# Row maxima split into a rounded part and the rest by GpSimd before the transposition, both transposed at once and copied out of PSUM by ScalarE

## The chip, the cores and the metric

The kernel runs on one core of a Trainium2 chip. The metric is the device time of one execution in microseconds, given as the median of several runs; a profile of one further execution shows where it goes. Engines are named TensorE (PE; its weight loads PEld), VectorE (DVE), ScalarE (ACT), GpSimd (POOL) and SyncE (SP, which only issues transfers).

## The reference

One layer on x of 2 x 1024 tokens by 512 channels, in float32: half a feed-forward, attention with 32 heads of 16 channels, half a feed-forward again.

```python
x = x + 0.5 * _L0_ffn_ref(_layernorm(x, axis=-1), ...)
x = x + _L0_attn_ref(_layernorm(x, axis=-1), wq, wk, wv, wo)
x = x + 0.5 * _L0_ffn_ref(_layernorm(x, axis=-1), ...)
...
scores = jnp.einsum('bqhd,bkhd->bhqk', xq, xk) * scale
scores = jnp.where(causal[None, None], scores, NEG_INF)
probs = jax.nn.softmax(scores.astype(jnp.float32), axis=-1)
```

The softmax needs the maximum of each row of scores. The change concerns how these maxima get to the place where they are subtracted.

## The kernel before, in words

The program is written out by hand for each engine, and semaphores order the engines. `SCHEDULE` is a list of positions that all engines walk through in the same order: `alone` (projections and feed-forward by themselves), `pre` (one unit of the first quads' maxima, then projection work beside it), `first`, and 192 `step`s of attention. Four heads make a quad (16 quads), and a quad has 12 steps (`NS`): steps 0 to 3 for the first half of its 1024 queries, 4 to 11 for the second. In a step TensorE computes the scores of the next step against keys (`pst`), some units of maxima for a later quad, and the product of probabilities and values (`po`).

The maxima are computed ahead, in `UNITS`. For a unit `max` TensorE multiplies queries with keys into a score buffer `psc` (three buffers in the steps, of which one is a bank of `fb`; two before), and VectorE reduces it to a column of `mx[0]` (queries of the first half) or `by_half`; after a quad's last unit VectorE joins the two halves of `by_half` into `mx[1]` (line 1169). The next quad's units follow at once. A unit `turnmax` (below: a turn) transposes `mx[half]`, 128x128, on TensorE into a score buffer (line 1497). There are 32 turns, two to a quad. `n == 15` and `n == 4` in `score_units` put them some units behind the maxima that they need: the turn of half 0 comes four units after the last maximum with `i < HQ`, the turn of half 1 four units into the next quad. In the steps a turn falls into the second part of step 1 (half 0) and step 9 (half 1); the last one, of quad 15, falls into step 8 of quad 14 with no units of a next quad in between. The two turns of quad 0 stand at `pre` positions, beside the projections.

After a turn VectorE splits the 16 rows in PSUM into a rounded part `mh` (float32r, negated) and the rest `ml` (function `split`, lines 1179 and 1182); a score buffer is free again when `mx_ok` counts that. SyncE then moves each of the two in two transfers into rows `DEEP` and `DEEP + 1` of the queries `qs` (`put_max`). The keys have ones in these rows, so that TensorE's score product subtracts the maximum.

GpSimd's program has, in order of positions: the rotation of keys and queries after the projection (`work`, four operations of 128x512 for each pair: lines 940, 941 and twice 946), which waits for VectorE's products (`f_free`) and for ScalarE's rounded copies (`rh_ok`); at `first`, the fill with ones of the third set of keys (line 890); and in the steps only DMA issues: `queries` (six issues for each half of a quad), `store_o`, `load_v`. The work of a `pre` position's items is done by GpSimd, ScalarE and VectorE one position later (`waiting`). The queries of quad 2 are issued at step 0 of quad 0 (twelve issues).

## Time and profile before

| | |
|---|---|
| time, median of 3 runs | 1537.84 us (1537.14 to 1539.9) |
| the profiled execution's own time | 1541.96 us |
| its span, first to last instruction | 1540.2 us |
| TensorE busy | 1438.0 us, 93% of the span |
| VectorE busy | 812.4 us, 53% |
| ScalarE busy | 510.5 us, 33% |
| GpSimd busy | 414.8 us, 27% |
| mean granted TensorE clock | 0.972 |

Busy shares are means over stages with different limits; the attention steps run from about 627 to 1095 us, the `pre` positions from about 529 to 627. A granted clock of 1.0 is 2.4 GHz, 0.5 is 1.2 GHz. A row of the trace in order of time gives start and duration in us; "[0.27 <-PE ...]" is the idle time of that engine just before the row and the instruction that ended it.

### The profile page before, as it was taken

How to read it: one execution, taken by the hardware profiler on the slowest of the kernel's cores; microseconds unless marked ns; L12 is line 12 of the kernel's file. 1: busy time of each engine (PE TensorE's matmuls, PEld its weight loads, DVE VectorE, ACT ScalarE, POOL GpSimd, SP SyncE). 2: the span in 40 equal slices, each digit the busy share in tenths (PEclk: the TensorE clock that was granted, in tenths of full speed). 3: DMA queues.
4: the chain of work that ended last, by engine and by line, in shares of the span. 5: the costliest groups of instructions: out<-in, count | busy, mean ns of one | idle time of the engine just before them, and what ended most of it. 6: DMA issues, size and time to landing. Idle time of an engine off the chain costs nothing.

```text
span 1540.2 us, 23290 instructions
## 1 busy us (share of the span) xinstructions
PE 1438.0 (93%) x9220; PEld 1010.4 (66%) x9220; DVE 812.4 (53%) x1424; ACT 510.5 (33%) x769; POOL 414.8 (27%) x490
## 2 busy tenths in 40 slices
PE   5899999979999998999999999999999998599999
PEld 4677778758878766454454454444587886488887
DVE  6664344532433474588888888885342232333222
ACT  3442221111111010466666666666311111011111
POOL 3431113653113242622222222231221122011111
PEclk9999999989999999799999999999999999799999
DMA  7247876758576565624334354331155675454653
GB/s 273 113 164 275 326 290 234 253 194 274 191 224 239 199 229 181 196 73 101 81 78 96 84 136 96 82 81 57 73 202 211 247 245 191 164 191 164 246 191 137
DMA packets 78395, 272.76 MB, mean 177 GB/s; under 512 B 14608, under 2 KB 26576, under 8 KB 56528
## 3 DMA queue, kind: packets, MB, share of 16 engines
q1 hardware_dynamic: 68304, 245.83, 46.4%
q0 software_dynamic: 9984, 25.44, 6.5%
q8 instruction: 75, 1.23, 0.3%
q14 instruction: 32, 0.26, 0.1%
HBM read 206.21 MB, written 64.49 MB: 176 GB/s over the span
## 4 chain that ended last, share of the span: by engine, by line
PE 80%; DMA 6%; ACT 5%; DVE 4%; issue 3%; SPq 1%; POOL 1%; ACTq 0%; DVEq 0%; POOLq 0%
PE fb L1357 52%; PE po L1553 9%; PE psc L1512 6%; DMA slot<-slots_scratch 4%; ACT probs L1303 3%; PE fb L1537 3%; PE pst L1537 3%; PE fb L1512 2%; PE fb L1478 1%; PE fb L1402 1%; PE psc L1478 1%; DMA out<-y 1%; DVE max_half L1166 1%; PE pst L1478 1%; PE psc L1497 1%
## 5 line engine op out<-in xcount | busy, mean ns | idle before, releaser
L1357 PE MATMUL fb<-xh,slot 128*128 128x512 f32 (+1 forms) x1664 | 534.5, 396 | 23.1 <-DMA slot<-slots_scratch 18.2
L1357 PEld LDWEIGHTS fb<-xh,slot 128*128 128x128 f32 (+1 forms) x1664 | 311.6, 187 | 97.3 <-DMA slot<-slots_scratch 20.1
L1357 PE MATMUL fb<-xl,slot 128*128 128x512 f32 (+1 forms) x832 | 326.3, 392 | 0.0
L935 POOL TENSOR_TENSOR gs<-gb,gs 128x512 fp32r<-128x512 f32 (+1 forms) x88 | 113.4, 1289 | 539.5 <-ACT gs L1278 539.4
L1357 PE MATMUL fb<-slot,gs 128*128 128x512 f32 (+1 forms) x1020 | 242.7, 395 | 5.4 <-DMA slot<-slots_scratch 5.4
L1357 PEld LDWEIGHTS fb<-slot,gs 128*128 128x128 f32 (+1 forms) x1020 | 190.5, 189 | 50.4 <-issue 10.5
L1166 DVE TENSOR_REDUCE max_half<-psc 128x1 f32<-128x512 f32 (+3 forms) x313 | 197.9, 656 | 42.9 <-PE psc L1512 22.3
L1303 ACT ACTIVATE probs<-pst 128x1024 f32<-128x1024 f32 x192 | 156.3, 814 | 160.8 <-PE pst L1478 120.5
L1253 ACT ACTIVATE th<-fb 128x512 f32<-128x512 f32 (+1 forms) x88 | 52.5, 596 | 438.9 <-PE fb L1357 437.0
L1357 PEld LDWEIGHTS fb<-xl,slot 128*128 128x128 f32 (+1 forms) x832 | 156.0, 188 | 33.1
L1085 DVE SCALAR_TENSOR_TENSOR ub<-th,fb 128x512 f32<-128x512 f32 (+1 forms) x88 | 60.4, 687 | 211.4 <-ACT th L1253 211.4
L1553 PE MATMUL po<-probs,vq 128*17 128x512 f32 (+3 forms) x1536 | 167.4, 509 | 0.1
L1303 ACT ACTIVATE probs<-fb 128x1024 f32<-128x1024 f32 x192 | 155.8, 811 | 0.1
L1104 DVE SCALAR_TENSOR_TENSOR y<-fb,y 128x512 f32<-128x512 f32 x96 | 66.1, 691 | 141.8 <-PE fb L1357 136.1
L1512 PE MATMUL psc<-ks,qs 48*128 48x512 f32 (+3 forms) x355 | 119.8, 437 | 2.3 <-DVE max_half L1166 1.2
L1094 DVE TENSOR_TENSOR gb<-ub,fb 128x512 f32<-128x512 f32 (+1 forms) x88 | 60.4, 687 | 108.1 <-PE fb L1357 108.0
L1357 PE MATMUL fb<-slot,xh 128*128 128x512 f32 x256 | 84.9, 414 | 18.7 <-issue 16.3
L1512 PEld LDWEIGHTS psc<-ks,qs 48*128 48x128 f32 x355 | 56.1, 191 | 70.1 <-issue 54.0
L1166 DVE TENSOR_REDUCE max_half<-fb 128x1 f32<-128x512 f32 (+2 forms) x135 | 84.4, 625 | 20.2 <-PE psc L1478 16.5
L1166 DVE TENSOR_REDUCE rowmax<-psc 128x1 f32<-128x384 f32 (+3 forms) x122 | 70.1, 592 | 40.2 <-PE psc L1478 20.9
L1278 ACT ACTIVATE gs<-gb 128x512 fp32r<-128x512 f32 (+1 forms) x88 | 55.2, 627 | 66.4 <-DVE gb L1094 66.4
L905 POOL DMA_DIRECT2D qs<-qh_scratch x88 | 44.4, 510 | 106.4 <-PE fb L1478 105.8
(109 smaller groups left out, 1696.4 us busy)
## 6 DMA issues: line engine op xcount, KB each, us to landing
slot<-slots_scratch SPq DMA_DIRECT2D x143, 1024.0 KB, 5.5
slots_scratch<-slot SPq DMA_DIRECT2D x17, 1024.0 KB, 3.9
slots_scratch<-stage SPq DMA_DIRECT2D x8, 1024.0 KB, 6.6
o_scratch<-osb POOLq DMA_DIRECT2D x32, 256.0 KB, 3.5
ks<-kh_scratch SPq DMA_DIRECT2D x44, 128.0 KB, 5.1
qs<-qh_scratch POOLq DMA_DIRECT2D x88, 64.0 KB, 2.5
v_scratch<-va SPq DMA_DIRECT2D x16, 272.0 KB, 2.1
vq<-v_scratch POOLq DMA_DIRECT2D x16, 272.0 KB, 7.1
```

The costliest lines, as they stand in the source:

```text
L935: nc.gpsimd.tensor_tensor(g[0:n, 1, :], gb[k % 2][0:n, :], g[0:n, 0, :].bitcast(F32), ALU.subtract).then_inc(gl_ok, 1)
L1085: nc.vector.scalar_tensor_tensor(out=ub[k % 2][0:r, :], in0=th[k % 2][0:r, :], scalar=1.0, in1=bank(u)[0:r, :], op0=ALU.add, op1=ALU.mult) ...
L1094: nc.vector.tensor_tensor(gb[k % 2][0:r, :], ub[k % 2][0:r, :], bank(u)[0:r, :], ALU.mult).then_inc(f_free, 1)
L1104: nc.vector.scalar_tensor_tensor(out=y[c % 2][:, t, :], in0=bank(u)[:, :], scalar=0.25, in1=y[c % 2][:, t, :], op0=ALU.mult, op1=ALU.add). ...
L1166: nc.vector.tensor_reduce(to, scores, AX.X, ALU.max).then_inc(mx_ok, 1)
L1253: nc.scalar.activation(th[k % 2][0:r, :], bank(u)[0:r, :], ACT.Tanh, scale=0.5).then_inc(th_ok, 1)
L1278: nc.scalar.activation(gs[G_FIRST[u] % GR][0:r, 0, :], gb[k % 2][0:r, :], ACT.Copy).then_inc(gh_ok, 1)
L1303: nc.scalar.activation(pr[g % 2][:, 2 * pair:2 * pair + 2, 0:width], pst[pair][:, :, 0:width], ACT.Exp, scale=SCALE).then_inc(ex_ok, 1)
L1357: last = nc.tensor.matmul(bank, w, x, start=i == 0, stop=i == len(pairs) - 1)
L1512: last[x] = nc.tensor.matmul(outs[x][:, n, :], qs[q % RINGQ][at, i // HQ, p, i % HQ * P:(i % HQ + 1) * P], ks[q % RINGQ][at, p, half * HAL ...
L1537: last = nc.tensor.matmul(pst[pair][:, x, 0:width], ks[q % RINGQ][at, pair, j * P:(j + 1) * P], qs[q % RINGQ][at, half, pair, HALF - width ...
L1553: last = nc.tensor.matmul(po[32 * h:32 * h + ONES, q0 - half * HALF:HALF], vq[q % 2][:, j, h, :], pr[g % 2][:, h, 0:width], start=j == 0, ...
```

## The change

GpSimd makes the two parts before the turn, out of `mx[half]` in SBUF: a multiplication by 1.0 that rounds, then a subtraction. Both parts stand side by side in `mparts[half]` (32 used columns of 128), and one turn transposes both. ScalarE copies the 32 rows out of PSUM with scale -1 into `mt`, from where SyncE moves them with the same four transfers. TensorE waits ahead of a turn for GpSimd's second operation (`low_ok`), and ahead of the next use of the buffer for ScalarE (`turned_ok`). VectorE's two instructions are gone, as is its wait for the cleared maxima. GpSimd's splits are issued at the position of their turn, ahead of that position's `queries` and of its rotation.

```diff
 TURN = [[UNITS.index(("turnmax", q, half)) for half in range(2)] for q in range(QUADS)]
+REDUCED = [sum(v[0] == "max" for v in UNITS[:u + 1]) for u in range(len(UNITS))]
 BEFORE_TURN = [max(n for n, v in enumerate(UNITS) if v[0] == "max" and v[1] == q) for q in range(QUADS)]
...
 SCHEDULE = schedule()
+def turns_of(kind, what, parts=(0, 1)):
+    events_of = [what] if kind == "pre" else [u for i in parts for u in OF_STEP[what][i]] if kind == "step" else []
+    return [u for u in events_of if UNITS[u][0] == "turnmax"]
 AT = {}
...
         rstd = [sb(f"rstd{i}", [P, CT], F32) for i in range(2)]
-        mx = [sb(f"rowmax{i}", [P, P], F32) for i in range(2)]
+        mx = [sb(f"rowmax{i}", [P, 4 * HQ], F32) for i in range(2)]
+        mparts = [sb(f"max_parts{i}", [P, P], F32) for i in range(2)]
         by_half = [sb(f"max_half{i}", [P, 4 * HQ], F32) for i in range(2)]
-        mh = [[sb(f"mh{i}{s}", [4 * HQ, P], F32R) for s in range(2)] for i in range(2)]
-        ml = [[sb(f"ml{i}{s}", [4 * HQ, P], F32R) for s in range(2)] for i in range(2)]
+        mt = [[sb(f"max_turned{i}{s}", [8 * HQ, P], F32R) for s in range(2)] for i in range(2)]
         edge = [sb(f"edge{i}", [P, ROWS], BF16) for i in range(2)]
...
         v_in = [sem(f"v_in{i}") for i in range(2)]
-        sc_ok, mx_ok, mxb_ok, mstep = sem("sc_ok"), sem("mx_ok"), sem("mxb_ok"), sem("mstep")
+        sc_ok, mx_ok, mxb_ok = sem("sc_ok"), sem("mx_ok"), sem("mxb_ok")
+        high_ok, low_ok, turned_ok = sem("high_ok"), sem("low_ok"), sem("turned_ok")
         m_in = [sem(f"m_in{i}") for i in range(2)]
...
                 def put_max(q, half):
-                    sp.wait_ge(mx_ok, TURN[q][half] + 1)
-                    for n, m in enumerate((mh[half], ml[half])):
+                    sp.wait_ge(turned_ok, 2 * q + half + 1)
+                    for n in range(2):
                         for x in range(2):
...
                             sp.dma_start(qs[q % RINGQ][to:to + 1, half, :, :].rearrange("o p t -> o (p t)").bitcast(F32),
-                                         m[q % 2][x * 2 * HQ:(x + 1) * 2 * HQ, :].bitcast(F32)).then_inc(m_in[half], 16)
+                                         mt[half][q % 2][(2 * n + x) * 2 * HQ:(2 * n + x + 1) * 2 * HQ, :].bitcast(F32)
+                                         ).then_inc(m_in[half], 16)
...
+                def split(u):
+                    _, q, half = UNITS[u]
+                    if half == 1:
+                        pool.wait_ge(mxb_ok, q + 1)
+                    else:
+                        pool.wait_ge(mx_ok, max(REDUCED[n] for n in range(u) if UNITS[n][0] == "max" and UNITS[n][2] < HQ))
+                    if q > 0:
+                        pool.wait_ge(sc_ok, TURN[q - 1][half] + 1)
+                    high, low = [mparts[half][:, i * 4 * HQ:(i + 1) * 4 * HQ] for i in range(2)]
+                    nc.gpsimd.tensor_scalar(high.bitcast(F32R), mx[half][:, :], 1.0, None, ALU.mult).then_inc(high_ok, 1)
+                    pool.wait_ge(high_ok, 2 * q + half + 1)
+                    nc.gpsimd.tensor_tensor(low.bitcast(F32R), mx[half][:, :], high, ALU.subtract).then_inc(low_ok, 1)
                 def store_o(q, half):
...
                             load_v(q)
+                    for u in turns_of(kind, what):
+                        split(u)
                     for job in QUERIES.get(pos, ()):
...
                             for i in range(2):
-                                pool.memset(mx[i][:, :], 0.0).then_inc(mclear, 1)
+                                pool.memset(mparts[i][:, :], 0.0).then_inc(mclear, 1)
                             pool.wait_ge(mclear, 2)
...
-                splits = [0]
                 def event(u):
-                    if UNITS[u][0] == "turnmax":
-                        split(u)
-                    else:
+                    if UNITS[u][0] == "max":
                         reduce(u)
...
                     dve.wait_ge(sc_ok, u + 1)
-                    to = mx[0][:, 0:4 * HQ] if i < HQ else by_half[half][:, :]
+                    to = mx[0][:, :] if i < HQ else by_half[half][:, :]
                     to = to.rearrange("p (x h i) -> p x h i", x=2, h=2)[:, x, ps_[0]:ps_[0] + len(ps_), i % HQ]
...
                     if u == BEFORE_TURN[q]:
-                        dve.wait_ge(mx_ok, u + 1)
-                        nc.vector.tensor_tensor(mx[1][:, 0:4 * HQ], by_half[0][:, :], by_half[1][:, :],
+                        dve.wait_ge(mx_ok, REDUCED[u])
+                        nc.vector.tensor_tensor(mx[1][:, :], by_half[0][:, :], by_half[1][:, :],
                                                 ALU.max).then_inc(mxb_ok, 1)
-                def split(u):
-                    _, q, half = UNITS[u]
-                    dve.wait_ge(sc_ok, u + 1)
-                    if q >= 2:
-                        dve.wait_ge(m_in[half], 64 * (q - 1))
-                    turned = psc[SCORE_BUFFER[u]][0:4 * HQ, 0:P]
-                    high, low = mh[half][q % 2], ml[half][q % 2]
-                    nc.vector.tensor_scalar(high[:, :], turned, -1.0, None, ALU.mult).then_inc(mstep, 1)
-                    splits[0] += 1
-                    dve.wait_ge(mstep, splits[0])
-                    nc.vector.scalar_tensor_tensor(out=low[:, :], in0=turned, scalar=-1.0,
-                                                   in1=high[:, :].bitcast(F32), op0=ALU.mult,
-                                                   op1=ALU.subtract).then_inc(mx_ok, 1)
...
                 waiting = []
-                cleared = False
                 for kind, what, items in SCHEDULE:
...
                     if kind == "pre":
-                        if not cleared:
-                            dve.wait_ge(mclear, 2)
-                            cleared = True
                         event(what)
...
+                def turned(u):
+                    _, q, half = UNITS[u]
+                    act.wait_ge(sc_ok, u + 1)
+                    if q >= 2:
+                        act.wait_ge(m_in[half], 64 * (q - 1))
+                    nc.scalar.activation(mt[half][q % 2][:, :], psc[SCORE_BUFFER[u]][0:8 * HQ, 0:P], ACT.Copy,
+                                         scale=-1.0).then_inc(turned_ok, 1)
                 def output(q, half):
...
                     flush(2 if kind == "first" else 1)
+                    for u in turns_of(kind, what, (0,)):
+                        turned(u)
                     if kind == "step" and what % NS in (HQ - 1, NS - 1):
                         output(what // NS, 0 if what % NS == HQ - 1 else 1)
+                    if kind == "step":
+                        for u in turns_of(kind, what, (1,)):
+                            turned(u)
...
                         pe.wait_ge(ex_ok, 2 * STEPS)
-                        pe.wait_ge(mx_ok, len(UNITS))
+                        pe.wait_ge(mx_ok, REDUCED[-1])
+                        pe.wait_ge(turned_ok, 2 * QUADS)
                     if what == "prep":
...
                     if SCORE_BEFORE[u] is not None:
-                        pe.wait_ge(mx_ok, SCORE_BEFORE[u] + 1)
+                        old = SCORE_BEFORE[u]
+                        if UNITS[old][0] == "turnmax":
+                            pe.wait_ge(turned_ok, 2 * UNITS[old][1] + UNITS[old][2] + 1)
+                        else:
+                            pe.wait_ge(mx_ok, REDUCED[old])
...
                     free_scores(u)
-                    if half == 1:
-                        pe.wait_ge(mxb_ok, q + 1)
-                    else:
-                        pe.wait_ge(mx_ok, max(n for n in range(u) if UNITS[n][0] == "max" and UNITS[n][2] < HQ) + 1)
-                    nc.tensor.transpose(psc[SCORE_BUFFER[u]][:, 0:P], mx[half][:, :], ident[:, :]).then_inc(sc_ok, 1)
+                    pe.wait_ge(low_ok, 2 * q + half + 1)
+                    nc.tensor.transpose(psc[SCORE_BUFFER[u]][:, 0:P], mparts[half][:, :], ident[:, :]).then_inc(sc_ok, 1)
```

GpSimd's program around the first turn (quad 0, half 0), before. Four rows make one rotation (`th` and `ub` are the two halves, `gs` the low parts):

```order
L940 TENSOR_TENSOR th<-th,gb 128x512 [waits f_free]
L941 TENSOR_TENSOR ub<-ub,gb 128x512
L946 TENSOR_TENSOR gs<-th,gs 128x512 [waits rh_ok,rope_ok]
L946 TENSOR_TENSOR gs<-ub,gs 128x512 [waits rh_ok,rope_ok]
L940 TENSOR_TENSOR th<-th,gb 128x512 [waits f_free]
```

and with the change:

```order
L965 TENSOR_TENSOR th<-th,gb 128x512 [waits f_free]
L966 TENSOR_TENSOR ub<-ub,gb 128x512
L971 TENSOR_TENSOR gs<-th,gs 128x512 [waits rh_ok,rope_ok]
L971 TENSOR_TENSOR gs<-ub,gs 128x512 [waits rh_ok,rope_ok]
L939 TENSOR_SCALAR max_parts<-rowmax 128x16 [waits mx_ok]
L941 TENSOR_TENSOR max_parts<-rowmax,max_parts 128x16 [waits high_ok]
L965 TENSOR_TENSOR th<-th,gb 128x512 [waits f_free]
```

The split stands behind the whole of one rotation and ahead of the next.

TensorE's program at the same turn, before (the turn is the row with `rowmax`):

```order
L1512 MATMUL psc<-ks,qs 128x512 [waits mx_ok,q_in0,k_in0]
L1512 MATMUL psc<-ks,qs 128x512 [waits mx_ok]
L1402 MATMUL fb<-ident,xn 128x128 [waits norm_ok,f_free]
L1402 MATMUL fb<-ident,xn 128x128 x3
L1497 MATMUL psc<-ident,rowmax 128x128 [waits mx_ok]
L1357 MATMUL fb<-xh,slot 128x512 [waits f_free]
```

and with the change:

```order
L1533 MATMUL psc<-ks,qs 128x512 [waits mx_ok,q_in0,k_in0]
L1533 MATMUL psc<-ks,qs 128x512 [waits mx_ok]
L1422 MATMUL fb<-ident,xn 128x128 [waits norm_ok,f_free]
L1422 MATMUL fb<-ident,xn 128x128 x3
L1518 MATMUL psc<-ident,max_parts 128x128 [waits low_ok,mx_ok]
L1376 MATMUL fb<-xh,slot 128x512 [waits f_free]
```

The order is the same; the turn reads `max_parts` and waits for `low_ok` besides the buffer's release.

GpSimd's program around the third turn (quad 1, half 0), from the fill with ones on, before:

```order
L890 MEMSET xl 32x2048 [waits rl_ok,f_ok]
L890 MEMSET xl 32x2048
L905 DMA xh<-qh_scratch 16x2x512 [waits ones_ok]
L905 DMA xh<-qh_scratch 16x2x512 x3
L905 DMA xh<-ql_scratch 16x2x512 x2
L905 DMA xh<-qh_scratch 16x2x512 [waits ones_ok]
L905 DMA xh<-qh_scratch 16x2x512 x3
L905 DMA xh<-ql_scratch 16x2x512 x2
L920 DMA o_scratch<-osb 128x512 [waits o_ok]
```

and with the change:

```order
L901 MEMSET xl 32x2048 [waits rl_ok,f_ok]
L901 MEMSET xl 32x2048
L916 DMA xh<-qh_scratch 16x2x512 [waits ones_ok]
L916 DMA xh<-qh_scratch 16x2x512 x3
L916 DMA xh<-ql_scratch 16x2x512 x2
L916 DMA xh<-qh_scratch 16x2x512 [waits ones_ok]
L916 DMA xh<-qh_scratch 16x2x512 x3
L916 DMA xh<-ql_scratch 16x2x512 x2
L939 TENSOR_SCALAR max_parts<-rowmax 128x16 [waits sc_ok,mx_ok]
L941 TENSOR_TENSOR max_parts<-rowmax,max_parts 128x16 [waits high_ok]
L945 DMA o_scratch<-osb 128x512 [waits o_ok]
```

The split of that turn stands behind the two fills and the twelve DMA issues of quad 2's queries.

## Rows read from the trace of the kernel before

**Rows 1.** Busy us by engine in a stretch of the attention stage, granted clock (PEclk), DMA.

```profile
560.00:1065.00 505.00, 484.43 (x4778) 252.55 (x4776) 400.23 (x729) 290.81 (x399) 150.85 (x237) 0.96 0.42 109
```

**Rows 2.** Waits, 560 to 1065 us: who for whom, us in total, times, longest.

```profile
PEld psc L1512 <- DVE max_half L1166: 19.1, 46, 0.5
...
PEld psc L1497 <- DVE max_half L1166: 10.2, 15, 1.3
```

**Rows 3.** Instructions in order of time, TensorE: six of the turns.

```profile
553.40 0.33 PE L1497 MATMUL psc<-ident,rowmax 128*128 128x128 f32 x1 [0.19 <-DVE max_half L1166]
...
602.50 0.27 PE L1497 MATMUL psc<-ident,rowmax 128*128 128x128 f32 x1
...
636.87 0.48 PE L1497 MATMUL psc<-ident,rowmax 128*128 128x128 f32 x1
...
840.68 0.33 PE L1497 MATMUL psc<-ident,rowmax 128*128 128x128 f32 x1
...
860.21 0.33 PE L1497 MATMUL psc<-ident,rowmax 128*128 128x128 f32 x1
...
1065.52 0.30 PE L1497 MATMUL fb<-ident,rowmax 128*128 128x128 f32 x1 [0.68 <-DVE rowmax L1169]
```

**Rows 4.** Instructions in order of time, VectorE, around three turns.

```profile
837.92 0.68 DVE L1166 TENSOR_REDUCE rowmax<-fb 128x1 f32<-128x512 f32 x1
...
841.98 0.43 DVE L1166 TENSOR_REDUCE max_half<-fb 128x2 f32<-128x256 f32 x1 [0.27 <-PE psc L1478]
...
858.23 0.17 DVE L1169 TENSOR_TENSOR rowmax<-max_half 128x16 f32<-128x16 f32 x1
...
1065.20 0.17 DVE L1169 TENSOR_TENSOR rowmax<-max_half 128x16 f32<-128x16 f32 x1
```

**Rows 5.** Groups by line, VectorE: the split (busy us, mean ns).

```profile
L1182 DVE SCALAR_TENSOR_TENSOR ml<-psc,mh 16x128 fp32r<-16x128 f32 x31 | 8.6, 278 | 1.1
...
L1179 DVE TENSOR_SCALAR mh<-psc 16x128 fp32r<-16x128 f32 x31 | 8.3, 269 | 1.1 <-PE psc L1497 1.1
```

**Rows 6.** Groups by line, GpSimd: three operations (busy us, mean ns, idle before).

```profile
L935 POOL TENSOR_TENSOR gs<-gb,gs 128x512 fp32r<-128x512 f32 (+1 forms) x88 | 113.4, 1289 | 539.5 <-ACT gs L1278 539.4
...
L956 POOL TENSOR_TENSOR on<-on,sm 128x1024 f32<-128x1024 f32 x8 | 19.0, 2386 | 0.1
...
L951 POOL TENSOR_TENSOR rstd<-var,minus_half 128x4 f32<-128x4 f32 x12 | 12.2, 1019 | 104.4 <-DVE var L1059 104.4
```

**Rows 7.** Instructions in order of time, GpSimd, ahead of four of the turns.

```profile
556.50 1.27 POOL L946 TENSOR_TENSOR gs<-ub,gs 128x512 fp32r<-128x512 f32 x1
...
606.00 1.27 POOL L946 TENSOR_TENSOR gs<-ub,gs 128x512 fp32r<-128x512 f32 x1
...
643.02 1.00 POOL L905 DMA_DIRECT2D xh<-ql_scratch  x2
...
837.67 0.92 POOL L914 DMA_DIRECT2D vq<-v_scratch  x1
```

**Rows 8.** Instructions in order of time, ScalarE, after a steady turn.

```profile
841.38 0.39 ACT L1303 ACTIVATE probs<-pst 128x256 f32<-128x256 f32 x1 [1.37 <-PE pst L1478]
```

**Rows 9.** Chain of work that ended last, by time: start us, us, what.

```profile
602.77 2.76 PE fb L1357 x12
...
605.54 5.06 DMA slot<-slots_scratch
...
610.65 5.49 PE fb L1357 x12
```

**Rows 10.** Busy us in two stretches, columns as in the first group.

```profile
610.00:613.00 3.00, 2.35 (x6) 1.87 (x7) 0.00 (x0) 0.85 (x2) 3.00 (x3) 0.50 0.89 321
...
629.00:646.00 17.00, 16.05 (x109) 7.30 (x109) 7.75 (x14) 10.16 (x15) 15.57 (x22) 0.53 0.74 171
```

**Rows 11.** Instructions that write the row maxima: ns min/median/max.

```profile
L1169 DVE TENSOR_TENSOR rowmax<-max_half x16: 174/175/1914, 594.1 to 1065.2; 128x16 f32<-128x16 f32 x16
```

## The prediction

> **What bounds the kernel now.** I read the stretch of busy times over the attention stage first. From 560 to 1065 us TensorE is busy 484 of 505 us and VectorE 400 [rows 1]: TensorE sets the pace, and VectorE has a fifth of its time free. The list of waits shows what VectorE costs TensorE: weight loads waited 19.1 us for maxima in 46 small pieces and 10.2 us ahead of turns [rows 2]. A load's wait is not yet TensorE's: at the two steady turns I looked at, 840.68 and 860.21, the row of the turn itself shows no idle time [rows 3].
>
> Then I read one quad (steps 0 to 11) instruction by instruction. Its turns stand in step 1 (half 0) and step 9 (half 1). The maximum behind the split of half 0 starts at 841.98, released by TensorE after VectorE idled 0.27 us [rows 4]. So the split lies in VectorE's slack.
>
> **What is removed.** 32 times two VectorE instructions, 269 + 278 ns [rows 5], 17.5 us in all. They delay nothing that TensorE waits for: the maxima ahead of them were done before them, and the one behind waits for TensorE. Gain 0; the upper bound is in the third rival.
>
> **What a split costs on GpSimd.** No row has a GpSimd product or difference on 128x16. The two sizes of its elementwise operation, 1289 ns at 512 columns and 2386 at 1024 [rows 6], give 2.14 ns a column and 0.19 us beside, so 0.23 us each and 0.45 for both. With 0.1 us for the second one's wait on the first (estimate) a split is 0.55 us. To this comes 0.15 us from its end to the turn, which is what passes between the end of VectorE's joined maximum at 1065.37 and the turn at 1065.52 [rows 3, 4]. The bounds are nothing, and 1.02 us an operation, GpSimd's price for 128x4 [rows 6], which is a power and not a product; I take 0.55, since the split is of the kind of the first two rows.
>
> A rule speaks against the move: the rows show 0.55 us for the pair on VectorE [rows 5], and the Trainium skill, "GPSIMD Engine Reference", in its opening section, says that VectorE is roughly twice as fast for ordinary elementwise arithmetic. By that rule the pair would take 1.1 us on GpSimd, an estimate from that page; no run here shows it. The sum below would then grow by 0.55 us at each of four places, 2.2 us.
>
> **The steady turns: hidden.** Half 0 needs the maxima that end at 837.92 + 0.68 = 838.60 [rows 4]. GpSimd issues the load of vq until 837.67 + 0.92 = 838.59 [rows 7], so it is just free; the split ends at 839.2, and TensorE comes to the turn at 840.68 [rows 3]: 1.3 us to spare after the hop. For half 1 VectorE's joined maximum ends at 858.40 [rows 4], the split at 859.0, and the turn is at 860.21: 1.0 us to spare. Nothing in GpSimd's queue stands before it there that isn't long issued. ScalarE's copy of 32x128 takes at most the 0.39 us of its 128x256 exponential, and ScalarE idles 1.37 us ahead of that exponential [rows 8]; the turn ends at 841.01, the copy at 841.4, when the exponential starts. Cost 0 for 28 turns.
>
> **The four other turns: GpSimd's queue.** A split waits in the order of GpSimd's program, and the changed order puts other work ahead of it.
> - First turn (quad 0, half 0). Ahead stands a whole rotation of four operations, which follows two late products of VectorE and ends at 556.50 + 1.27 = 557.77 [rows 7]. With 0.55 + 0.15 the turn starts at 558.5, where it started at 553.40 [rows 3]: 5.1 us. TensorE's projections are queued behind it.
> - Second turn (quad 0, half 1). Again a rotation, which ends at 606.00 + 1.27 = 607.27 [rows 7]: turn at 608.0 against 602.50 [rows 3], 5.5 us. The 5.06 us that TensorE waits soon after for weights [rows 9] don't swallow this: that transfer starts when the twelve products behind the turn (602.77 to 605.53) are done, so it moves with them.
> - Third turn (quad 1, half 0, step 1). Ahead stand the fills with ones and the twelve DMA issues of the third quad's queries, the last of which ends at 644.02 [rows 7]. Turn at 644.7 against 636.87 [rows 3]: 7.85 us. The issues don't wait for TensorE's steps, so they don't move away with it.
> - Last turn (quad 15, half 1). No later maxima stand between the joined maximum and the turn, and TensorE already idles for it (0.68 us [rows 3]). The split is inserted whole: 0.55 and a hop to GpSimd, 0.65 us.
>
> Stalls: 5.1 + 5.5 + 7.85 + 0.65 = 19.1 us.
>
> **The clock.** After the wait of 5.06 us for weights the twelve products took 5.49 us instead of 2.76 [rows 9], at a granted clock of 0.50 (1.2 GHz) in 610 to 613 [rows 10]. The first two stalls are as long as that wait, and behind each stand twelve such products: 2.7 us each, 5.4. The third falls where the granted clock is 0.53 from 629 to 646 already [rows 10]: 0, with 3 us either way, as the low stretch may end sooner or later than now.
>
> Sum: 19.1 + 5.4 = 24.5 us. The profiled execution took 1541.96 us (span 1540.2 and 1.8 around it), 4.1 above the median of the runs, so I expect it at 1566.5 and the median at 1537.84 + 24.5 = **1562 us**.
>
> **Rivals.**
> 1. The stalls come, but part is given back. No half clock behind the first two: +19.1, 1557. A low stretch of now falls away besides (2.7), or the second stall is swallowed by the weight transfer, with its clock (24.5 - 8.2): +16.3, 1554. For it: VectorE and GpSimd catch up while TensorE stands. Against: that transfer depends on TensorE's own products.
> 2. Every turn is late. At 1.02 us an operation a split is 2.15 us; steady half 0 then comes 0.2 us late (14 times), half 1 0.5 us (14 times), 10 us in all, and the four other places 1.6 us more each, 6.4: 1579. It decides above some 0.8 us an operation. A variant: VectorE's joined maximum took 1914 ns once instead of 175 [rows 11]; if GpSimd's operations and VectorE's so block each other at each split (1.7 us more), 28 turns would be 0.4 to 0.7 us late, 15 us, 1577. Against the variant: one of 16 shows it, and around the splits VectorE has reductions out of PSUM. The Trainium skill, "SBUF — State Buffer", section "Who interferes with whom", states an exclusive lock on ports that the two engines share, taken by VectorE with two inputs in SBUF but never by a reduction on trn2. The one long joined maximum agrees with the first half of that rule; by the second half the variant adds nothing.
> 3. Other side, faster: VectorE is the hidden bound. If all of the 29.3 us of named waits [rows 2] went with the freed 17.5 us, the time were 1562 - 29 = 1533. It decides once more than 24.5 us come back. Against it stand the 0.27 us that VectorE idles right behind the split.
> 4. No change: the stalls are half as long (9.5, and 2.7 of clock), and 10 us of rival 3 come back: 1540.
>
> **How the numbers follow.** Forecast 0.63 (1558 to 1570: 0 to 0.3 us more for a split at four places, 3 us at the third turn, either end of the clock's term); rival 1 0.17; rival 2 0.11, of which 0.03 for the variant; rival 3 0.05; rival 4 0.04. The range reaches down through rival 1, to 1552, and up to 1573, short of rival 2. A measurement of this kernel can tell 0.2% (3 us) from no change: slower 0.91, same 0.04, faster 0.05.
>
> **What would show it.** Right: TensorE idles about 5, 5.5 and 8 us ahead of the first three turns, and the instruction it waits for is GpSimd's second one; the half clock lies behind the first two; steady turns show no idle TensorE; GpSimd's two instructions take 0.2 to 0.3 us each. Wrong: no idling there; steady quads shorter by half a microsecond or more (rival 3) or longer (rival 2); a GpSimd operation of 16 columns near 1 us.

## The result and the profile after

| | kernel before | changed kernel |
|---|---|---|
| median of the runs, us | 1537.5 (4 runs) | 1565.0 (4 runs) |
| ratio, 95% interval | 1 | 1.0177, 1.0133 to 1.0220 |
| profiled execution: time, span, us | 1542.0, 1540.2 | 1569.4, 1567.7 |
| mean granted clock in it | 0.972 | 0.964 |

The change costs 27.5 us (20.4 to 33.8 by the interval); 1562 was forecast, with a range from 1552 to 1573. Timed runs of one and the same kernel lie far apart here, with the mean granted clock moving with them: beside the first four experiments the kernel before took from 1528.3 us at 0.979 to 1542.3 at 0.967, and one of the kernels below spreads over 22 us. So small differences are read from ratios with their intervals, and stalls from the profiles.

The list of TensorE's waits of the changed kernel has two lines that answer to nothing of before (us in total, times, longest):

```profile
PE psc L1518 <- POOL max_parts L941: 21.5, 4, 10.3
...
PE fb L1518 <- POOL max_parts L941: 1.3, 1, 1.3
```

L1518 is the turn, L941 the second GpSimd instruction of a split: five turns of 32 wait for it, 22.8 us. In order of time on TensorE, eight rows that stand for [rows 3] (idle time ahead of a row, and what ended it, in brackets):

```profile
559.10 0.45 PE L1518 MATMUL psc<-ident,max_parts 128*128 128x128 f32 x1 [5.17 <-POOL max_parts L941]
...
614.85 0.45 PE L1518 MATMUL psc<-ident,max_parts 128*128 128x128 f32 x1 [5.26 <-POOL max_parts L941]
...
659.81 0.45 PE L1518 MATMUL psc<-ident,max_parts 128*128 128x128 f32 x1 [10.33 <-POOL max_parts L941]
...
826.01 0.33 PE L1518 MATMUL psc<-ident,max_parts 128*128 128x128 f32 x1
...
854.62 0.33 PE L1518 MATMUL psc<-ident,max_parts 128*128 128x128 f32 x1
...
1010.38 0.30 PE L1518 MATMUL psc<-ident,max_parts 128*128 128x128 f32 x1 [0.79 <-POOL max_parts L941]
...
1059.24 0.38 PE L1533 MATMUL fb<-ks,qs 48*128 48x256 f32 x1 [1.43 <-DVE rowmax L1189]
...
1096.53 0.30 PE L1518 MATMUL fb<-ident,max_parts 128*128 128x128 f32 x1 [1.33 <-POOL max_parts L941]
```

The first three turns stall; two steady ones (826.01 and 854.62) show no idle time and lie 28.61 us apart. The turn at 1010.38 (quad 13, half 0) stalls a little, and so does the last one. The row at 1059.24 is no turn; it comes back below. On GpSimd, in order of time, ahead of turns ([rows 7] of before):

```profile
557.16 1.26 POOL L971 TENSOR_TENSOR gs<-ub,gs 128x512 fp32r<-128x512 f32 x1
558.40 0.26 POOL L939 TENSOR_SCALAR max_parts<-rowmax 128x16 fp32r<-128x16 f32 x1
558.74 0.22 POOL L941 TENSOR_TENSOR max_parts<-rowmax,max_parts 128x16 fp32r<-128x16 f32 x1
...
612.91 1.27 POOL L971 TENSOR_TENSOR gs<-ub,gs 128x512 fp32r<-128x512 f32 x1
...
614.48 0.22 POOL L941 TENSOR_TENSOR max_parts<-rowmax,max_parts 128x16 fp32r<-128x16 f32 x1
...
658.03 1.00 POOL L916 DMA_DIRECT2D xh<-ql_scratch  x2
659.11 0.25 POOL L939 TENSOR_SCALAR max_parts<-rowmax 128x16 fp32r<-128x16 f32 x1
659.44 0.22 POOL L941 TENSOR_TENSOR max_parts<-rowmax,max_parts 128x16 fp32r<-128x16 f32 x1
...
824.63 0.22 POOL L941 TENSOR_TENSOR max_parts<-rowmax,max_parts 128x16 fp32r<-128x16 f32 x1
...
1008.71 0.92 POOL L925 DMA_DIRECT2D vq<-v_scratch  x1 [2.16 <-issue]
...
1010.02 0.22 POOL L941 TENSOR_TENSOR max_parts<-rowmax,max_parts 128x16 fp32r<-128x16 f32 x1
```

A split starts the moment the work ahead of it in GpSimd's program ends: a rotation twice, the queries' DMA issues once, the load of vq once. Its maxima had been ready long before at the first three. The groups by line give the prices (busy us, mean ns; [rows 5, 6] of before):

```profile
L939 POOL TENSOR_SCALAR max_parts<-rowmax 128x16 fp32r<-128x16 f32 x32 | 8.0, 249 | 132.0 <-DVE rowmax L1192 129.8 <-DVE rowmax L1189 1.0
L941 POOL TENSOR_TENSOR max_parts<-rowmax,max_parts 128x16 fp32r<-128x16 f32 x32 | 7.1, 221 | 2.7
...
L1317 ACT ACTIVATE max_turned<-psc 32x128 fp32r<-32x128 f32 x31 | 8.2, 266 | 46.4 <-PE psc L1518 46.4
```

Busy time by stretch, in the columns of [rows 1] (the clock stands behind the five engines):

```profile
649.70:670.10 20.40, 10.29 (x69) 5.54 (x71) 4.95 (x9) 5.40 (x8) 12.45 (x23) 0.52 0.67 153
700.00:920.00 220.00, 214.58 (x2367) 107.88 (x2366) 181.58 (x319) 148.88 (x216) 70.71 (x148) 1.00 0.39 84
1059.30:1083.00 23.70, 23.70 (x185) 11.85 (x189) 12.30 (x22) 10.99 (x18) 2.81 (x6) 0.52 0.25 81
```

Around the third turn, and again from 1059 to 1083 us, TensorE runs at its lower clock (1.2 GHz); between them it has the full one, but for a short stretch near 926. What follows compares when the turns start, in us from the start of each profile, and takes the time between two turns as the measure of a stretch:

| turn | before | changed | shift |
|---|---|---|---|
| 1 (quad 0, half 0) | 553.40 | 559.10 | 5.7 |
| 2 (quad 0, half 1) | 602.50 | 614.85 | 12.35 |
| 3 (quad 1, half 0) | 636.87 | 659.81 | 22.9 |
| 4 (quad 1, half 1) | 659.89 | 682.92 | 23.0 |
| 28 (quad 13, half 1) | 1004.52 | 1029.89 | 25.4 |
| 32 (quad 15, half 1) | 1065.52 | 1096.53 | 31.0 |
| end of the span | 1540.2 | 1567.7 | 27.5 |

The additional waits are 5.0 + 5.3 + 10.3 + 0.8 + 0.65 = 22.0 us (the first turn waited 0.19 before, the last 0.68); the other 5.5 us go with the clock, as net shifts beyond the waits: 2.4 by the third turn, 1.5 in a short low stretch near 926, 5.0 in the long one at 1059, and 3.5 given back behind the last turn, where the kernel before had a low stretch and the changed one none.

### The profile page after: what moved, and what is told of

Its sections match the earlier page's. It is cut to its first block, busy times and chain, and to the rows that moved or that the text cites. A ratio compares the mean times of both kernels' runs of the same rounds, so it can differ in the third digit from the quotient of the medians.

```text
span 1567.7 us, 23351 instructions
## 1 busy us (share of the span) xinstructions
PE 1444.7 (92%) x9220; PEld 1016.1 (65%) x9220; DVE 797.4 (51%) x1360; ACT 519.3 (33%) x801; POOL 432.4 (28%) x554
## 4 chain that ended last, share of the span: by engine, by line
PE 77%; DMA 7%; ACT 4%; DVE 4%; issue 3%; POOL 3%; SPq 2%; ACTq 0%; DVEq 0%; POOLq 0%
PE fb L1376 50%; PE po L1574 9%; PE psc L1533 6%; DMA slot<-slots_scratch 5%; ACT probs L1308 3%; PE fb L1558 3%; PE pst L1558 3%; PE fb L1533 2%; PE fb L1498 1%; POOL gs L971 1%; PE fb L1422 1%; PE psc L1498 1%; DMA out<-y 1%; POOL xh L916 1%; PE psc L1518 1%
## 5 line engine op out<-in xcount | busy, mean ns | idle before, releaser
L1234 ACT ACTIVATE xh<-fb 128x512 fp32r<-128x512 f32 x48 | 27.6, 595 | 132.3 <-PE fb L1422 132.3
```

## The experiments

The theory: the loss is GpSimd's order. A split of 0.56 us is free wherever GpSimd is free, and three times it stands behind work that isn't urgent. The rivals: every turn is later; VectorE's relief hides part of the loss; the clock does something by itself.

**The changed kernel again.**

> The changed kernel once more, unchanged, with more runs. It was measured at 1560.5 to 1569.9 us, in two groups some 9 us apart, against 1537.5 before. Theory (GpSimd's queue): the three first turns of maxima, which stand behind rotations and queries in GpSimd's program, stall TensorE by 5.2, 5.3 and 10.3 us, and a long half-clock stretch behind a later short pause (at 1059 us, 23.9 us long against 10.2 before) adds some 7 us in a part of the runs only: again 1560 and 1569, and no run between. Rival (the turn is late everywhere by a varying amount): a spread without groups, and stalls at the steady turns in the new profile.

1565.5 us (6 runs, 1560.6 to 1569.0), ratio 1.0202 (1.0168 to 1.0237), beside 17 other runs of the kernel before. The runs fill the space between the ends, so there are no two groups: that part of the expectation is wrong. The new profile has the same stalls but the third: 5.17, 5.26, 7.95, 0.79 and 1.33 us.

**All three splits earlier in GpSimd's program.**

```
+EARLY = {TURN[0][0]: ("pre", 12), TURN[0][1]: ("pre", 43), TURN[1][0]: ("first", None)}
...
-                    for u in turns_of(kind, what):
+                    for u in splits_at(kind, what):
                         split(u)
```

> Only GpSimd's order changes: the split of the first turn stands ahead of the rotation that delayed it, that of the second ahead of its rotation, that of the third ahead of the last rotation, the memset and the queries. Theory (queue): the three stalls (20.8 us) and the clock behind them go; left are 0.8 us at the turns behind the load of values and 0.65 us at the last turn, so 1537.5 + 1.4 = 1539, range 1537 to 1542. Rival (turning is later at all 32 turns, or the extra half clock comes from the turning itself): it stays at 1552 or above. Rival (VectorE relieved of 17.5 us was a bound): below 1536.

Ratio 1.0019 (0.9991 to 1.0047), median 1540.7. TensorE's rows of this kernel, five turns and the pause in quad 13:

```profile
553.37 0.33 PE L1527 MATMUL psc<-ident,max_parts 128*128 128x128 f32 x1 [0.20 <-DVE max_half L1198]
...
599.69 0.27 PE L1527 MATMUL psc<-ident,max_parts 128*128 128x128 f32 x1
...
633.09 0.48 PE L1527 MATMUL psc<-ident,max_parts 128*128 128x128 f32 x1
...
981.73 0.30 PE L1527 MATMUL psc<-ident,max_parts 128*128 128x128 f32 x1 [0.78 <-POOL max_parts L950]
...
1030.62 0.38 PE L1542 MATMUL fb<-ks,qs 48*128 48x256 f32 x1 [1.43 <-DVE rowmax L1198]
...
1067.88 0.30 PE L1527 MATMUL fb<-ident,max_parts 128*128 128x128 f32 x1 [1.32 <-POOL max_parts L950]
```

The three stalls are gone, and nearly all of the loss with them; the small two remain. Same GpSimd instructions, same VectorE relief, same ScalarE copies: only the order differs. It also shows that "every turn is later" is wrong: from turn 4 to turn 25 this kernel takes 296.42 us, and the kernel before 296.49.

**The third alone, and the first two alone.** The same edit with one entry, or with two.

> Only the third turn's split (first half of the second quad) is moved ahead of the last rotation, the memset and the queries; the first two stay behind their rotations. Theory (queue): the third stall goes, 10.3 us, and the first two with the clock behind them stay, 12.6 us by the shift that the profile showed ahead of the third turn, and 1.4 us later: 1537.5 + 14 = 1551.5, range 1549 to 1555. Rival (the third stall only took up what the first two left, so that it comes back elsewhere): 1557 or more. Rival (steady turns late): 1557 or more too, with waits for the split in steps.

> Only the splits of the first two turns are moved ahead of their rotations; the third stays behind the memset and the queries. Theory (queue): their 10.5 us and the clock behind them go, and the third turn waits as the prediction had it without a shift ahead of it, 7.9 us, with the clock behind it 0 to 3 us, and 1.4 us later: 1537.5 + 9.3 = 1547, range 1545 to 1551. If the third stall does not depend on the first two it is 10.3 us and the time 1549 to 1552. Rival (steady turns late): 1555 or more.

`early_third`: ratio 1.0150 (1.0103 to 1.0197), 23 us above before, 1561.9 median: 10 us more than expected, and within what its rivals gave (1557 or more), though its profiled execution took 1542.3 at a granted clock of 0.979; the other five took 1555 to 1564 at 0.961 to 0.971. In the profile the two waits of 5.18 and 5.26 us are there, the third turn waits for nothing (first row), and from turn 4 to turn 25 it takes 296.45 us, so no stall comes back in the steady turns. In this execution the clock stayed full through the quads 13 and 14 (second row, a stretch in the columns above), which it did in no other profile of a kernel with the pause described next. The slower runs have no profile: that they differ by the clock is read from their granted clocks alone.

```profile
648.42 0.33 PE L1527 MATMUL psc<-ident,max_parts 128*128 128x128 f32 x1
```
```profile
1000.00:1060.00 60.00, 56.39 (x620) 28.11 (x616) 49.17 (x83) 41.31 (x59) 21.38 (x30) 1.00 0.35 93
```

`early_two`: ratio 1.0114 (1.0082 to 1.0146), 17.5 us, median 1552.0: 1 us past the upper end. Its third turn waits 7.95 us, as the prediction had it. So each part pays for its own stalls, and both pay more than the stalls. What is over goes with a lower granted clock (0.963 and 0.966, medians of the runs, against 0.975 in the kernel before); where it lies in the slower runs isn't shown.

**The pause of quad 13.** A TensorE pause of 1.4 us stood in all six profiles so far (1059.24 in the changed kernel), the one before too (the row below), so it is not of the change.

```profile
1033.88 0.38 PE L1512 MATMUL fb<-ks,qs 48*128 48x256 f32 x1 [1.44 <-DVE rowmax L1166]
```

GpSimd's program has more in the steps than DMA issues: in the quads 13 and 15 it also prepares the attention's output for a later product, with operations of 128x1024. One of them meets VectorE's join of the maxima, as `early_all` shows it, first on VectorE, then on GpSimd:

```profile
1028.33 1.90 DVE L1201 TENSOR_TENSOR rowmax<-max_half 128x16 f32<-128x16 f32 x1
```
```profile
1027.85 2.35 POOL L996 TENSOR_TENSOR xl<-on,xh 128x1024 fp32r<-128x1024 f32 x1 [5.26 <-ACT xh L1275]
```

The joined maximum, 0.17 us elsewhere ([rows 11] have the one of 1.91), ends when GpSimd's subtraction ends. In the kernel before the two start at 1031.58 and 1031.10 and end together as well (1033.49 and 1033.45). To take the meeting away, in the kernel before:

```
-    prepare = {(QUADS - 3) * NS + 3: 0, (QUADS - 3) * NS + 7: 1, ...
+    prepare = {(QUADS - 3) * NS + 3: 0, (QUADS - 3) * NS + 6: 1, ...
```

> The kernel before with one edit: the second of the two large GpSimd preparations that lie in the fourteenth quad (128x1024 each) is issued one step earlier, so that its subtraction is over when VectorE joins the maxima of the next quad. In all six profiles the joined maximum takes 1.9 us there against 0.18 elsewhere, TensorE pauses for 1.4 us, and the clock then falls to half for 0, 10.2 or 23.9 us. Theory (these two meet, and the pause brings the half clock): the pause goes and the half clock with it, 58.3 - 1.4 = 57 us from the turn at 1004.5 to the last one, against 61.0 before, and the kernel is 1.4 to 9 us faster, likeliest 5. Rival (the clock falls there whatever TensorE did): only 1.4 us, and the stretch stays in the profile. Rival (the preparation one step earlier delays ScalarE's exponentials): up to 3 us slower.

Ratio 0.9965 (0.9949 to 0.9980): faster by 5.4 us. VectorE, GpSimd and the stretch, of this kernel:

```profile
1030.39 0.17 DVE L1169 TENSOR_TENSOR rowmax<-max_half 128x16 f32<-128x16 f32 x1
```
```profile
1027.23 2.37 POOL L962 TENSOR_TENSOR xl<-on,xh 128x1024 fp32r<-128x1024 f32 x1 [2.70 <-ACT xh L1261]
```
```profile
1000.00:1060.00 60.00, 56.94 (x629) 28.23 (x621) 50.47 (x95) 39.92 (x55) 16.53 (x16) 1.00 0.31 84
```

The subtraction ends at 1029.60, the joined maximum starts at 1030.39 and takes 0.17 us; no pause, and the full clock. The time from turn 28 to turn 32 says what such a pause costs: 56.1 us here; with the pause 58.3 at full clock (`early_third`), 61.0 in the kernel before, and 66.6 in four profiles (the changed kernel, `again`, `early_all`, `early_two`). So the half clock behind a pause of 1.4 us costs 0 to 8 us, by the run, and it can account for part of the spread of the kernels here.

**The best version of the change, and VectorE's work given back.** `best` has the three early splits, the preparation one step earlier, and the load of vq behind the split:

```
-                            if q + 1 < QUADS:
-                                load_v(q + 1)
+                        if j == 1 and 0 < q < QUADS - 1:
+                            load_v(q + 1)
```

> The changed kernel with the three first splits moved ahead (as in the run early_all), the load of values issued behind the split instead of ahead of it, and the large preparation one step earlier (as in the run meet_before). Theory: early_all's 1540.7 or so, less 0.8 us at the turn behind the load, less what meet_before gains, so 1 to 10 us below early_all and, against the kernel before, 0.5 to 8 us faster. Rival (half clock comes anyway): 2 us below early_all, no change against before. Rival (VectorE relieved now shows): more than 10 us below before.

Ratio 0.9986 (0.9964 to 1.0009), median 1533.6. The turn of quad 13 (981.86) waits no more and the pause is gone; but the last turn still waits, and in this profile the half clock comes there (a row of TensorE's, then the stretch). Behind the same wait of 1.3 us the changed kernel, `again`, `early_third` and `early_two` kept the full clock, and `early_all` kept it for 15 us:

```profile
1058.09 0.30 PE L1527 MATMUL fb<-ident,max_parts 128*128 128x128 f32 x1 [1.32 <-POOL max_parts L950]
```
```profile
1059.20:1082.80 23.60, 23.34 (x156) 7.58 (x148) 0.00 (x0) 16.15 (x23) 8.23 (x5) 0.52 0.06 24
```

`vector_back` is `early_all` with two VectorE instructions put back at each turn, on spare tiles. They are 16x128, as those of the kernel before were [rows 5], not 32x128, and read from SBUF and not from PSUM:

```
+                    if UNITS[u][0] == "turnmax":
+                        dve.wait_ge(sc_ok, u + 1)
+                        nc.vector.tensor_scalar(given[0][:, :], given[2][:, :], -1.0, None, ALU.mult)...
...
+                        nc.vector.scalar_tensor_tensor(out=given[1][:, :], in0=given[2][:, :], scalar=-1.0, ...
```

> The run early_all with VectorE's old work given back: at each turn VectorE again waits for it and issues the two 32x128 instructions of the kernel before, here on a spare tile that nobody reads. Theory (the 17.5 us taken from VectorE are worth nothing): as early_all within the spread, 1533 to 1542, waits for VectorE in the steps unchanged. Rival (VectorE's time is worth something, and the change's loss was partly paid by it): slower than early_all by 3 us or more.

Ratio 1.0056 (1.0036 to 1.0075), median 1544.4, above the theory's range; the intervals of the two kernels overlap. Its stretch from turn 4 to turn 25 took 297.77 us against 296.42, so 1.35 us is VectorE's; the rest of what the two profiles differ by lies ahead of turn 4 and behind turn 25. In its profile the clock was 0.52 from 987 to 1000, behind the wait of 0.79 at the turn of quad 13, where `early_all` kept the full clock behind 0.78. As the kernel before, with such a pair at each turn, has 296.49, the 1.35 us belong to my version of the pair (it waits for both instructions, the old one for the first alone; that this is the reason is argued, not shown). The run leaves its question open; the last pair below answers it.

**A longer split.** Eight more GpSimd instructions ahead of each split, on `early_all`:

```
+                    for n in range(8):
+                        nc.gpsimd.tensor_scalar(spare[n][:, :], mx[half][:, :], 1.0, None, ALU.mult)...
```

> The run early_all with eight more GpSimd instructions ahead of each split (128x16, of the rounding's form, some 0.25 us each, together about 2.0 us by that), whose results nobody reads. It measures the spare time of the steady turns. Theory (1.3 us spare at the first half's turn, 1.0 at the second's): 14 x 0.7 + 14 x 1.0 = 24 us, and up to 2 at each of the turns that already wait (last, and behind the load), so 24 to 30 us above early_all. Rival (no spare, every turn is already late): 2.0 x 30 = 60 us. Rival (far more spare than worked out): 0 to 5 us.

Ratio 1.0222 (1.0201 to 1.0242), 31 us above `early_all` by the ratios. On GpSimd, and then four of its turns on TensorE:

```profile
658.51 1.74 POOL L951 TENSOR_SCALAR spare<-rowmax 128x16 f32<-128x16 f32 x8 [9.58 <-DVE rowmax L1205]
660.22 0.24 POOL L952 TENSOR_SCALAR max_parts<-rowmax 128x16 fp32r<-128x16 f32 x1
660.55 0.22 POOL L954 TENSOR_TENSOR max_parts<-rowmax,max_parts 128x16 fp32r<-128x16 f32 x1
```
```profile
660.92 0.30 PE L1531 MATMUL psc<-ident,max_parts 128*128 128x128 f32 x1 [0.62 <-DVE rowmax L1202]
...
670.40 0.30 PE L1531 MATMUL psc<-ident,max_parts 128*128 128x128 f32 x1 [0.36 <-POOL max_parts L954]
...
999.45 0.45 PE L1531 MATMUL psc<-ident,max_parts 128*128 128x128 f32 x1 [2.47 <-POOL max_parts L954]
...
1094.11 0.30 PE L1531 MATMUL fb<-ident,max_parts 128*128 128x128 f32 x1 [3.03 <-POOL max_parts L954]
```

The eight push the split back by 1.71 us (658.51 to 660.22), not 2.0. The turns of half 1 then wait 0.61 to 0.62 us and those of half 0 0.36 to 0.37, at every steady quad. The first row names a reduction of VectorE as what ended the wait, but in `early_all` the same turn starts (655.86) before that reduction ends (656.43), so it doesn't wait for it; GpSimd's split ends 0.15 us ahead of the turn, as elsewhere. So the spare time is 1.71 - 0.61 = 1.10 us at half 1 and 1.71 - 0.36 = 1.35 at half 0, where the prediction had 1.0 and 1.3. Where a turn was late already, all 1.7 us are added (0.79 to 2.47, 1.32 to 3.03). The steady waits make 10.3 us from turn 4 to turn 25 (306.74 against 296.42); all waits together come to 16 us more than in `early_all`. The other 15 us of the ratio go with the clock (0.960 in this profile, 0.970 in that of `early_all`), for which the expectation had nothing: that 24 to 30 us were expected and 31 came is luck, as its waits of 0.7 and 1.0 us at each turn were too long.

**The last turn one step later, with the change and without it.** TensorE waited at the last turn because nothing stood between the last maxima and it. In both kernels it goes behind the next step's products:

```
+LATEST = next(g for g, parts in enumerate(OF_STEP) if len(UNITS) - 1 in parts[1])
+OF_STEP[LATEST][1].remove(len(UNITS) - 1)
+OF_STEP[LATEST + 1][1].append(len(UNITS) - 1)
```

> The run best with the last turn of all issued one step later, behind that step's products with the values, so that its chain of join, split and turn runs beside TensorE's work. In the run best TensorE waited 1.32 us there and the clock fell to half 0.9 us after that wait ended, for 23.9 us. Theory (a pause of over a microsecond inside the steps brings the half clock in most runs): the wait goes, and the half clock behind it, so 1.3 us and up to 12 us below best: 1522 to 1530 against 1534 before. Rival (the clock falls there for another reason): 1.3 us below best, 1532. Rival (the turned maxima now reach the queries too late): a wait of the last scores for them, above best.

> The run meet_before (old split on VectorE, one preparation a step earlier) with the last turn one step later as well. Here the wait was 0.68 us, and only 6.8 us at half clock came some 12 us after it. Theory: 0.7 us below meet_before, and at most 3.4 us more, 1526 to 1530. With best_later_turn it tells what the change itself is worth once nothing of it is late: the same within 2 us, if VectorE's 17.5 us and GpSimd's 15 us are both hidden. Rival (VectorE relieved is worth something): best_later_turn is faster by 3 us or more. Rival (the turn by GpSimd costs something at every turn): slower by 3 us or more.

With the change: ratio 0.9967 (0.9945 to 0.9988), median 1530.9. Without it: 0.9958 (0.9935 to 0.9981), 1531.4. Both medians lie 1 us or so above what was expected, beside a kernel before of 1536.1. Both beat that kernel, by as much: the ratios differ by 1.4 us, and their intervals leave some 5 us either way. From turn 4 to turn 25 they take 296.42 and 296.52 us. So once nothing of the change is late, it is worth nothing either way that can be measured: the VectorE time that it frees was hidden, and the GpSimd time that it takes is hidden too. What these versions gain comes from the preparation (`meet_before` alone has 0.9965); what the later last turn adds, 1 us without the change and 3 with it, is within the intervals. The change has no part in either.

**The three first stalls alone.** `best_later_turn` without the table of early splits.

> The run best_later_turn with the first three splits put back where the change has them, so that the three first stalls are alone in it. It prices them with the clock behind them, without the later pauses. Theory: 5.2 + 5.3 + 8 to 10.3 = 18.4 to 20.8 us of waits, and 0 to 6 us of clock, so 18 to 27 us above best_later_turn. Rival (the three stalls bring a longer half clock, also later in the program): 28 us or more above. Rival (the change's loss sat mostly in the later pauses): under 15 us above.

Ratio 1.0120 (1.0087 to 1.0154); against `best_later_turn` that is 1.53% or 23.5 us, and the profiled spans differ by 24.5 (1552.5 and 1528.0). The turns of this kernel:

```profile
560.35 0.45 PE L1521 MATMUL psc<-ident,max_parts 128*128 128x128 f32 x1 [5.17 <-POOL max_parts L944]
...
614.48 0.45 PE L1521 MATMUL psc<-ident,max_parts 128*128 128x128 f32 x1 [5.26 <-POOL max_parts L944]
...
659.50 0.45 PE L1521 MATMUL psc<-ident,max_parts 128*128 128x128 f32 x1 [7.91 <-POOL max_parts L944]
```

18.3 us of waits, 0.2 of which the other kernel has too, so 6.4 us lie beyond them. Against the turns of `best_later_turn` (554.01, 601.88, 635.13, 658.01) the shifts are 6.3, 12.6, 24.4 and 24.0: beside the waits 1.4 us came before the first turn or at it, 1.0 more by the second, 3.9 by the third.

## Why the prediction was right, and where it missed

- **Price of a split: right.** 0.249 + 0.221 us, 0.34 from start to start, 0.56 from the start to the end (558.40 to 558.96), and 0.14 us to the turn; forecast 0.55 and 0.15. The pair takes 0.47 us on GpSimd, against 0.55 for the pair that VectorE did before, on other tiles (16x128, out of PSUM). The Trainium skill, "GPSIMD Engine Reference", opening section, has VectorE at about twice GpSimd's speed for ordinary elementwise work. On one and the same form, 128x16 in SBUF, the trace doesn't agree: VectorE's joined maximum takes 0.175 us and GpSimd's subtraction 0.221, 1.3 times as long, and the 2.2 us that the rule would have added were not there.
- **Steady turns hidden: right, for 27 of 28.** Their spare time was 1.35 and 1.10 us. The miss is the turn of quad 13, half 0, 0.79 us: the prediction read one steady quad and said 28. Ahead of the load of vq before that turn GpSimd stands idle for 2.16 us, ahead of the other loads in the steps for 0.24 at most; the kernel before has 2.17 us at the same issue, where no turn depended on it. What it stands for there isn't shown.
- **VectorE's freed time worth nothing: right.** 296.42 against 296.49 us for 21 turns, and equal ratios of the last pair.
- **The first two stalls: right** (5.17 and 5.26; forecast 5.1 and 5.5). **The last: right** (1.33 - 0.68 = 0.65).
- **The third stall: right in three profiles** (7.95, 7.95, 7.91; forecast 7.85), **10.33 in the profiled execution of the change.** GpSimd sets the date of the turn, 45 us behind the second turn (44.96 in the one, 45.08 and 45.02 in `again` and `only_first_three`). What varies is when TensorE comes there: in the changed kernel it had the full clock from 630 to 650 us, came 2.4 us sooner and waited longer. Such a wait takes up what the clock would have cost: the two are not to be added. And the step "the issues don't move away with it" failed. Between the second turn and the third GpSimd waits twice for VectorE's products, which are made from TensorE's (8.31 and 9.68 us in the changed kernel, its two rows below this list). So the issues moved with the first two stalls. Had they stayed where they were, TensorE would have come 12 us later to a split that was done, and the third stall would have been gone; the 7.85 us hold because both moved, which the prediction had denied.
- **The clock: the size came out by luck.** 5.4 us were put as 2.7 behind each of the first two stalls, by twelve products at half clock. The half clock does lie there in the changed kernel, but not for all of the twelve: up to the next row they take 4.2 us behind the first stall (559.21 to 563.38) and 5.2 behind the second (614.95 to 620.16), against 2.9 at both places before, so 1.3 and 2.3 us. Of these 2.4 are left by the third turn; the 5.5 us of the whole span come from there, from 1.5 and 5.0 us late in the steps and from 3.5 given back behind them, none of which the prediction had. With the three first stalls alone 6.4 us were measured, of which 3.9 lie between the second turn and the third. Not in the sum: the half clock behind pauses of about a microsecond late in the steps. The change adds 1.44 us of waits there. By the ratios it costs 1.0202 - 1.0120 = 0.8% beyond the first three stalls, of which 0.4% are the pauses that the kernel before has itself (1 - 0.9958); of the other 0.4%, 6 us, the intervals leave some 8 us either way, so its size stays open.

```profile
623.01 1.26 POOL L965 TENSOR_TENSOR th<-th,gb 128x512 f32<-128x512 f32 x1 [8.31 <-DVE gb L1153]
...
637.63 1.28 POOL L965 TENSOR_TENSOR th<-th,gb 128x512 f32<-128x512 f32 x1 [9.68 <-DVE gb L1153]
```

So the waits are settled: they repeat within 2.4 us, and the order of GpSimd's program makes and unmakes them. The sum missed by 3 us, 24.5 against 27.5: 2.5 of the third stall and 0.8 of the turn of quad 13. The clock behind the waits does not repeat; what decides in a given run whether 0, 10, 24 or 31 us of half clock follow the same pause was not found.

## What to carry to other kernels

Before work is moved to an idle engine, read not its busy share but what its program has in front of the moved instruction each time it comes, in every quad and not in one: an in-order queue makes 0.56 us into 5 to 10. If the instruction is short and its input early, put it further ahead in that engine's program; that took back all three stalls. Look at the two ends of a pipeline (its filling and its last item) separately from the steady part, since that is where nothing covers a longer chain.

## What the runs showed of the hardware

- The same pause of 1.4 us in dense work was followed by full clock in one profile, by some 10 us at half clock in two (the kernel before and `vector_back`), by 24 us (1059.3 to 1083.0 at 0.52) in four, and by 31 us in `split_longer`; from turn 28 to turn 32 the first took 58.3 us, the two 61.0 and 62.0, the four 66.6. Without the pause TensorE had the full clock there, up to the last turn, in all five profiles.
- A VectorE maximum of two 128x16 tiles in SBUF took 1.90 us instead of 0.17 and ended with GpSimd's 128x1024 subtraction that had begun 0.5 us earlier, while that subtraction took its usual 2.35. The Trainium skill, "SBUF — State Buffer", section "Who interferes with whom", has an exclusive lock on ports that the two engines share: a VectorE instruction with two inputs in SBUF contends with a GpSimd instruction that reads SBUF, and the order of issue decides who blocks. The trace agrees: VectorE's came second and ended 0.03 us behind GpSimd's. One step's distance between the two was worth 5.4 us (3.1 to 7.8), the pause and the clock behind it together.
